# The front of a three-stage kernel reordered: later loads for the late weights, and another order of the two batches

## The chip, the cores and the metric

One Trainium2 chip, all 8 NeuronCores. Every core runs the same program on its own two batch entries (of 16) and exchanges nothing. The metric is the device time of the slowest core, in microseconds (us). Three runs of the kernel before gave 192.53, 193.5 and 195.0 us, median 193.5.

## The reference

Ids go in, a residual stream of width 192 comes out, through three layers:

```python
# layer 1: features of a token: table rows, rows by variable id, running counts over the sequence
valid = (has_int > 0) & (token_ids not in (0, 1, 2));  tok_log_v = tok_log * valid
prev_count = cumsum(valid) - valid;  prev_logsum = cumsum(tok_log_v) - tok_log_v
fam_pc = cumsum(fam_onehot * valid) - ...      # 16 families, counts and log sums
g_pc   = cumsum(group_onehot * valid) - ...    # 32 groups, counts and log sums
feat = concat(table values, variable values, 11 running features)        # 37 wide
h = scale * (gelu(layernorm(feat) @ W1 + b1) @ W2 + b2)                   # 192 wide
# layer 2: a selective scan over the sequence, on layernorm(h)
# layer 3: a feed-forward with weights clipped and rounded to 4 bits, on layernorm(h)
```

In what follows the front is layer 1 and what layer 2 computes ahead of its first scan.

## The kernel before

A core holds two batch entries of 512 tokens, each as four tiles of 128 tokens on the partitions. The order of the instructions on each engine is written out by hand: each engine's block ends its setup with one loop over a list of steps, each a function and a batch, and the engines meet at semaphores.

SyncE issues the loads in the order of lines 401 to 431: token ids, variable ids of batch 0 (broadcast to 128 partitions, 256 KB), the variables' integers (`vint`), variable ids of batch 1, the weights of layer 1, scales, `w2raw` (576 KB), projection weights, `wdtp`, `abias`, `d_row`, `rms_row`, `wraw_lo` and `wraw_hi` (384 and 192 KB, the first feed-forward weight), `aa` rows, biases. GpSimd (POOL) gathers the token table with indirect DMAs, four for a batch entry (L452), those of batch 1 behind three masks (`before`, `shift`, `edge`, L464 to L466), and computes the reciprocal deviations in two instructions (L476, L478). 

Through the front, batch 0 and batch 1 do the same in turn. TensorE looks up the variables by a one-hot matmul (L1204, 8 for a batch); VectorE (DVE) forms the values to be counted (`running`, L883 to L893), once the gathers have landed; TensorE makes the running sums (`running_sums`, L1214 to L1221); DVE forms `features` (L911 to L927) and `statistics_of_features` (L866, L870); POOL the reciprocal deviation; DVE `normalize_features` (L937); TensorE turns it (L1239), ScalarE (ACT) copies it (L598), TensorE multiplies by `W1` (`hidden`, L1245), ACT applies the gelu (L604), TensorE multiplies by `W2` (`embed`, L1250). `turn_x` of batch 0 comes behind `embed` of batch 1 in TensorE's list, and all of layer 2's setup behind that. The first scan (L1081) ends the front. `keep_clock(n)` (L1196) issues n matmuls of 128 x 256 whose results nobody reads; they stand in TensorE's list where it would sit idle.

`scale_weight(0)` on DVE, which needs `wraw_lo` and `wraw_hi`, stands ahead of `normalize_features(1)`. ACT loads its function table for the gelu at the start and changes it before the softplus of layer 2.

## Time and profile before

| | us |
|---|---|
| the three runs | 192.53, 193.5, 195.0 |
| the profiled execution's own time | 194.2 |
| its spans, core 0 to core 7 | 189.1, 190.6, 188.9, 186.9, 192.4, 185.9, 190.3, 189.9 |
| core 4, last gather issued to its data in use | 12.65 to 22.0 |
| core 4, start of the first scan | 61.10 |

A span goes from a core's first instruction to its last; the time is 1.8 us over the longest span. The profile page is that of core 4, the slowest. All times within an execution count from the core's own start. PEclk is the clock that TensorE was granted, 1.00 for 2.4 GHz and 0.50 for 1.2 GHz.

### The profile page before, as it was taken

The numbers are of one execution on the slowest core, as the hardware profiler recorded it, in microseconds if no ns is written. First come the engines' busy times: TensorE is split into PE (matmuls) and PEld (weight loads), VectorE is DVE, ScalarE is ACT, GpSimd is POOL, SyncE is SP. The second block draws the span as 40 slices with busy tenths as digits, with TensorE's granted clock in tenths as the row PEclk, the third lists the DMA queues.
The fourth block names the chain that finished last, engine by engine and source line by source line (L and its number), as shares of the span: only waits on it lengthen the run. The fifth ranks groups of instructions, "written<-read, shape, count | busy, mean of one in ns | idle before, by whom it ended". The sixth has DMA issues, their size and how long they took to land.

```text
span 192.4 us, 2915 instructions; the slowest of 8 cores (185.9 to 192.4 us)
## 1 busy us (share of the span) xinstructions
PE 152.3 (79%) x1019; PEld 124.9 (65%) x1021; DVE 146.1 (76%) x329; ACT 107.5 (56%) x218; POOL 105.3 (55%) x92
## 2 busy tenths in 40 slices
PE   7299299998999598899829299586995988299971
PEld 5288185655679498789729199475784878177441
DVE  6424367779999999999932499996994983998294
ACT  2010104628997999989372043199699594015770
POOL 4880023330019999399999970599948409213000
PEclk9859759999999879999997958999998799969999
DMA  5667500000000000000000000000000000100102
GB/s 36 108 164 100 178 3 0 0 0 0 3 0 2 0 3 3 0 0 3 0 0 0 0 0 3 0 0 0 5 2 0 0 3 0 41 0 3 41 0 82
DMA packets 5538, 3.78 MB, mean 20 GB/s; under 512 B 2402, under 2 KB 4948, under 8 KB 5524
## 3 DMA queue, kind: packets, MB, share of 16 engines
q1 hardware_dynamic: 4980, 3.56, 8.5%
q0 software_dynamic: 256, 0.03, 0.5%
q8 instruction: 8, 0.13, 0.3%
q10 hardware_dynamic: 288, 0.01, 0.1%
q14 instruction: 6, 0.05, 0.1%
HBM read 2.81 MB, written 0.79 MB: 19 GB/s over the span
## 4 chain that ended last, share of the span: by engine, by line
PE 30%; ACT 20%; POOL 20%; DVE 14%; issue 8%; DMA 6%; POOLq 0%; DVEq 0%
POOL skip L532 7%; PE banks L1196 6%; PE banks L1330 5%; ACT prod L736 5%; ACT abar L726 5%; DMA feat<-in_tok_table,tok_sb 5%; PE banks L1353 4%; DVE e L1081 4%; POOL feat L452 3%; POOL w L350 3%; DVE acc L1100 2%; POOL w L354 2%; PE banks L1214 2%; PE banks L1278 2%; PE banks L1375 1%
## 5 line engine op out<-in xcount | busy, mean ns | idle before, releaser
L1330 PE MATMUL banks<-bidiag,w 128*128 128x129 f32 (+1 forms) x384 | 54.2, 297 | 13.3 <-DVE e L1081 9.4
L1330 PEld LDWEIGHTS banks<-bidiag,w 128*128 128x128 f32 x384 | 50.4, 210 | 15.6 <-DVE e L1081 9.3
L1081 DVE TENSOR_TENSOR_SCAN e<-banks,abar 128x512 f32<-128x512 f32 x48 | 56.1, 1207 | 5.3 <-PE banks L1330 5.3
L350 POOL TENSOR_TENSOR w<-s,bc 128x1024 f32<-128x1024 f32 x15 | 29.5, 1965 | 13.5 <-DVE s L1005 13.5
L726 ACT ACTIVATE abar<-xT_lo,abias_lo 128x512 f32<-128x512 f32 x32 | 22.6, 734 | 20.7 <-DVE e L1081 20.6
L1353 PE MATMUL banks<-ident,e 128*128 128x128 f32 x192 | 28.7, 300 | 5.9 <-DVE e L1081 3.8
L1353 PEld LDWEIGHTS banks<-ident,e 128*128 128x128 f32 x192 | 24.2, 155 | 8.8 <-issue 4.8
L532 POOL TENSOR_TENSOR skip<-skip,prod 128x768 f32<-128x768 f32 x12 | 21.8, 1814 | 13.7 <-ACT prod L736 13.3
L1100 DVE SCALAR_TENSOR_TENSOR acc<-banks,bc,acc 128x192 f32<-128x192 f32 x72 | 24.9, 408 | 5.1 <-PE banks L1353 5.0
L1196 PE MATMUL banks<-up 128*128 128x256 bf16 x120 | 18.4, 303 | 1.4 <-DVE wx_hi L835 1.4
L476 POOL TENSOR_SCALAR rstd<-mv 128x4 f32<-128x4 f32 x5 | 2.0, 402 | 29.2 <-DVE mv L870 29.2
L736 ACT ACTIVATE prod<-banks,bc 128x192 f32<-128x192 f32 x48 | 15.5, 430 | 3.4 <-POOL skip L532 3.1
L1196 PEld LDWEIGHTS banks<-up 128*128 128x128 bf16 x120 | 12.7, 110 | 6.5 <-issue 2.6
L354 POOL TENSOR_TENSOR w<-s,bc 128x512 f32<-128x512 f32 x15 | 16.5, 1098 | 0.0
L726 ACT ACTIVATE abar<-lndT_hi,abias_hi 128x512 f32<-128x512 f32 x16 | 11.6, 726 | 2.2 <-DVE e L1081 2.1
L452 POOL DMA_INDIRECT feat<-in_tok_table,tok_sb x8 | 8.0, 994 | 3.6 <-issue 2.0
L1196 PE MATMUL banks<-wq_lo 128*128 128x256 bf16 x63 | 8.5, 290 | 0.0
L1100 DVE SCALAR_TENSOR_TENSOR acc<-banks,bc,skip 128x192 f32<-128x192 f32 x8 | 2.9, 407 | 6.6 <-POOL skip L523 5.2
L548 POOL TENSOR_TENSOR xsum<-acc,down_bias 128x768 f32<-128x768 f32 x2 | 3.6, 1807 | 7.7 <-DVE acc L1100 7.7
L1196 PEld LDWEIGHTS banks<-wq_lo 128*128 128x128 bf16 x63 | 6.5, 105 | 1.1
L1375 PE MATMUL banks<-xqT,wq_hi 64*128 64x256 bf16 (+1 forms) x18 | 5.7, 315 | 1.8 <-ACT xqT L742 1.7
L808 ACT ACTIVATE rstd<-mv 128x2 f32<-128x2 f32 x2 | 0.4, 203 | 11.7 <-DVE mv L1147 11.7
(217 smaller groups left out, 248.8 us busy)
## 6 DMA issues: line engine op xcount, KB each, us to landing
out_h<-xn SPq DMA_DIRECT2D x4, 192.0 KB, 2.0
w2raw<-in_ffn_w2T SPq DMA_DIRECT2D x1, 576.0 KB
vid_b<-in_var_ids SPq DMA_DIRECT2D x2, 256.0 KB, 5.6
wraw_lo<-in_ffn_w1T SPq DMA_DIRECT2D x1, 384.0 KB, 7.0
aa_row<-in_alpha_a SPq DMA_DIRECT2D x1, 384.0 KB, 6.6
wraw_hi<-in_ffn_w1T SPq DMA_DIRECT2D x1, 192.0 KB, 9.1
feat<-in_tok_table,tok_sb POOLq DMA_INDIRECT x8, 3.9
aw_row<-in_alpha_w SPq DMA_DIRECT2D x1, 96.0 KB
```

The costliest lines, as they stand in the source:

```text
L350: first = eng.tensor_tensor(w[:, slot, :, 0:2, :], s[b][:, :, 0:P].unsqueeze(2).broadcast_to([P, JB, 2, P]), of_states.broadcast_to([P, JB ...
L354: return eng.tensor_tensor(w[:, slot, :, 2, :].rearrange("p j (a d) -> p j a d", a=2), s[b][:, :, P:D].unsqueeze(2).broadcast_to([P, JB, 2 ...
L452: pool.indirect_dma_start(out=feat[b][:, j, 0:NT], out_offset=None, in_=tok_table, in_offset=bass.IndirectOffsetOnAxis(ap=tok_sb[:, b * JB ...
L532: pool.tensor_tensor(skip[b][:, :, :], skip[b][:, :, :], prod[:, nn, :, :], ALU.add).then_inc(prod_added, 1)
L726: nc.scalar.activation(abar[:, tile % AR, :], src[:, :], ACT.Tanh, bias=bias, scale=-0.5).then_inc(a_ready, 1)
L736: last = nc.scalar.mul(prod[:, nn, j, :], e_ps[:, j, nn * D:(nn + 1) * D], bc[b][:, j, n:n + 1])
L1081: nc.vector.tensor_tensor_scan(e[:, tile % ER, :], v_ps[:, tile % VR, :], abar[:, tile % AR, :], 0.0, ALU.add, ALU.mult).then_inc(scan_don ...
L1100: nc.vector.scalar_tensor_tensor(acc[b][:, j, :], e_ps[:, j, nn * D:(nn + 1) * D], bc[b][:, j, n:n + 1], so_far[:, j, :], ALU.mult, ALU.ad ...
L1196: nc.tensor.matmul(v_ps[:, bank, 0:2 * P], idle[:, 0:P], idle[:, 0:2 * P], start=True, stop=True)
L1330: last = nc.tensor.matmul(v_ps[:, tile % VR, j * P:j * P + cols], w[:, group % WR, j, r, :], bidiag[:, 0:cols], start=(j == 0), stop=(j == ...
L1353: last = nc.tensor.transpose(dst, e[:, (TG * group + r) % ER, j * P:(j + 1) * P], ident[:, :])
L1375: return nc.tensor.matmul(dst, wq1_hi[:, c * P:(c + 1) * P], xqT[0:DH, 1, tokens], start=False, stop=True)
```

## The change

It touches only the front:

- SyncE: `vint` goes ahead of the two 256 KB id loads. `w2raw` leaves its place behind `aw2_row`, and `aw2_row` counts on another semaphore. SyncE waits for the gathers of batch 1 and only then issues `wraw_lo`, `wraw_hi`, `d_row`, `rms_row`, `w2raw` and what follows.
- POOL: the three masks come ahead of the gathers, and the gathers of both batches follow each other. POOL no longer computes the reciprocal deviation of batch 0's features.
- DVE: the tile of the idle matmuls and the three masks' tiles are cleared first. `running(1)` moves from behind `features(0)` to behind `normalize_features(0)`. The bias sum becomes a step of its own behind `statistics_of_features(0)`.
- ACT: it loads the table with logarithm and exponential first, computes batch 0's reciprocal deviation with them (two activations), copies the spread scales, and then loads the gelu's table.
- TensorE: `running_sums(1)` moves behind `hidden(0)`. The idle matmuls: 28 for 6 ahead of `running_sums(0)`; 16 for 8+2+4 between the running sums and `turn_xhat(0)`; 20 more between `embed(0)` and `turn_xhat(1)`; the 7 between `hidden(0)` and `embed(0)` are gone.

```diff
--- before.py
+++ after.py
@@ -323,7 +323,7 @@
         stored = sem("stored")
 
         TOWER_LOADS, ATTN_LOADS, FFN_LOADS = 7, 10, 4
-        BLANKS = 4 + 7 + 2 * BATCH
+        SUM_BLANKS, WDTP_BLANK, BLANKS = 4, 5, 4 + 7 + 2 * BATCH
         POOL_IDS, POOL_CUM, POOL_ALL = 2 + BATCH, 5 + BATCH, 9 + BATCH
 
         def after(eng, semaphore, value):
@@ -399,8 +399,8 @@
                 sp.dma_start(dst, src).then_inc(arrived, 16)
 
             load(tok_sb[:, :], tok_ids, k_tok)
+            load(vint[:, :], var_int, k_var)
             load(vid_b[0][:, :], var_ids[0:1, :].broadcast_to([NV, S]), vid_in[0])
-            load(vint[:, :], var_int, k_var)
             load(vid_b[1][:, :], var_ids[1:2, :].broadcast_to([NV, S]), vid_in[1])
             load(w1_sb[:, :], W1, k_tower)
             load(gamma_sb[:, :], ln_gamma, k_tower)
@@ -410,21 +410,22 @@
             load(w2_sb[H:H + 1, :], b2, k_tower)
             load(scale_sb[:, :], tok_scale[0:1, :].broadcast_to([H + 1, 1]), k_tower)
             load(aw1_col[:, :], alpha_w1_col, k_ffn_col)
-            load(aw2_row[:, :], alpha_w2[0:1, :].broadcast_to([P, D]), k_down_load)
-            load(w2raw[:, :, :], ffn_w2T.rearrange("(c p) d -> p c d", p=P), k_down_load)
+            load(aw2_row[:, :], alpha_w2[0:1, :].broadcast_to([P, D]), k_ffn_col)
             load(wx_lo[:, 0:2 * N], W_bc[0:P, :], k_attn)
             load(wx_hi[:, 0:2 * N], W_bc[P:D, :], k_attn)
             load(wx_lo[:, 2 * N:2 * N + R], W_dt[0:P, :], k_attn)
             load(wx_hi[:, 2 * N:2 * N + R], W_dt[P:D, :], k_attn)
-            sp.wait_ge(k_blank, 1)
+            sp.wait_ge(k_blank, WDTP_BLANK)
             load(wdtp[2 * N:2 * N + R, :], W_dtp, k_attn)
             load(wdtp[XR:XR + 1, :], b_dt, k_attn)
             load(abias_lo[:, :], A_log_lo, k_attn)
             load(abias_hi[:, :], A_log_hi, k_attn)
+            sp.wait_ge(gathered[LAST], 16 * JB)
+            load(wraw_lo[:, :], ffn_w1T[0:P, :], k_up_load)
+            load(wraw_hi[:, :], ffn_w1T[P:D, :], k_up_load)
             load(d_row[:, :], D_param[0:1, :].broadcast_to([P, D]), k_attn)
             load(rms_row[:, :], rms_scale[0:1, :].broadcast_to([P, D]), k_attn)
-            load(wraw_lo[:, :], ffn_w1T[0:P, :], k_up_load)
-            load(wraw_hi[:, :], ffn_w1T[P:D, :], k_up_load)
+            load(w2raw[:, :, :], ffn_w2T.rearrange("(c p) d -> p c d", p=P), k_down_load)
             load(aa1_row[:, :], alpha_a1[0:1, :].broadcast_to([P, D]), k_ffn_load)
             load(aa2_row[:, :], alpha_a2[0:1, :].broadcast_to([P, FF]), k_ffn_load)
             load(up_bias[:, :], ffn_b1, k_ffn_load)
@@ -458,13 +459,14 @@
             iota(col_id[:, :], [[1, NG]], 0)
             for b in range(BATCH):
                 iota(feat[b][:, :, VW + NT], [[P, JB]], 1)
-            pool.wait_ge(k_tok, 16)
-            gather(0)
-            pool.wait_ge(k_blank, BLANKS)
+            pool.wait_ge(k_blank, SUM_BLANKS)
             select_where(before[:, :], P, 0, 1.0, op=ALU.is_ge)
             select_where(shift[:, :], P, 1, 1.0)
             select_where(edge[:, :], P, -(P - 1), 1.0)
+            pool.wait_ge(k_tok, 16)
+            gather(0)
             gather(1)
+            pool.wait_ge(k_blank, BLANKS)
             select_where(ident[:, :], P, 0, 1.0)
             select_where(ident_bf[:, :], P, 0, 1.0)
             select_where(bidiag[:, :], P + 1, 0, 1.0)
@@ -495,7 +497,7 @@
                 pool.wait_ge(skip_done, 2 * b + 1)
                 pool.tensor_tensor(skip[b][:, :, :], skip[b][:, :, :], h0[b][:, :, :], ALU.add).then_inc(skip_done, 1)
 
-            for step, b in ((rstd_of_features, 0), (rstd_of_features, 1), (rstd_of_h0, 0), (rstd_of_h0, 1)):
+            for step, b in ((rstd_of_features, 1), (rstd_of_h0, 0), (rstd_of_h0, 1)):
                 step(b)
 
             def build_w(group):
@@ -585,7 +587,7 @@
 
             load(var_table[:, 0:NF], fam_onehot, k_var)
             load(var_table[:, NF:VW], var_cols, k_var)
-            nc.scalar.preload_act_table_set("gelu_and_others")
+            nc.scalar.preload_act_table_set("natural_log_exp_and_others")
 
             def copy_variables(b):
                 act.wait_ge(var_mm, b + 1)
@@ -613,6 +615,13 @@
                 act.wait_ge(k_spread_mm, 1)
                 nc.scalar.copy(inv_w1_row[:, 0:S], v_ps[:, 2, :])
                 nc.scalar.copy(inv_w1_row[:, S:FF], side[:, 0:FF - S]).then_inc(k_spread, 1)
+
+            def rstd_of_features(b):
+
+                act.wait_ge(stat1_done, 2)
+                nc.scalar.activation(rstd1[b][:, :], mv1[b][:, :, 1], ACT.Ln, bias=LN_EPS).then_inc(rstd1_done, 1)
+                act.wait_ge(rstd1_done, 1)
+                nc.scalar.activation(rstd1[b][:, :], rstd1[b][:, :], ACT.Exp, scale=-0.5).then_inc(rstd1_done, 1)
 
             def copy_h0(b):
                 for a in range(2):
@@ -705,7 +714,8 @@
                 act.wait_ge(lndT_mm, 2 * b + 1)
                 nc.scalar.copy(lndT_lo[b][:, :], turned(b, 0)).then_inc(lndT_done, 1)
 
-            for step, b in ((copy_variables, 0), (copy_variables, 1), (copy_alpha, 0), (copy_xhatT, 0), (hidden, 0), (copy_h0, 0),
+            for step, b in ((copy_variables, 0), (copy_variables, 1), (rstd_of_features, 0), (copy_alpha, 0),
+                            (load_gelu, 0), (copy_xhatT, 0), (hidden, 0), (copy_h0, 0),
                             (copy_xhatT, 1), (hidden, 1), (load_logarithms, 0), (copy_h0, 1), (copy_xT, 0), (copy_dtbc, 0),
                             (softplus, 0), (softplus_log, 0), (copy_xT, 1), (sum_squares, 0), (rms_of_delta, 0), (copy_dtbc, 1),
                             (clamp, 0), (copy_xsum, 0), (softplus, 1), (square_root, 0), (softplus_log, 1), (copy_xsum, 1), (load_gelu, 0), (copy_lndT, 0)):
@@ -834,12 +844,13 @@
             def blank(tile, value):
                 nc.vector.memset(tile, value).then_inc(k_blank, 1)
 
+            blank(busy[:, :], 0.0)
+            for tile in (before, shift, edge):
+                blank(tile[:, :], 0.0)
             blank(wdtp[0:XR, :], 0.0)
-            blank(busy[:, :], 0.0)
             blank(wx_lo[:, 2 * N + R:XR], 0.0)
             blank(wx_hi[:, 2 * N + R:XR], 0.0)
-            for tile, value in ((before, 0.0), (ones, 1.0), (shift, 0.0), (edge, 0.0), (ident, 0.0), (bidiag, 0.0),
-                                (ident_bf, 0.0)):
+            for tile, value in ((ones, 1.0), (ident, 0.0), (bidiag, 0.0), (ident_bf, 0.0)):
                 blank(tile[:, :], value)
             for b in range(BATCH):
                 blank(hidT[b][H:H + 1, :], 1.0)
@@ -900,6 +911,8 @@
                 dve.wait_ge(k_tower, 16 * TOWER_LOADS)
                 nc.vector.tensor_scalar(w1g[:, :], w1_sb[:, :], gamma_sb[:, 0:1], None, ALU.mult)
                 nc.vector.tensor_scalar(w2_sb[:, :], w2_sb[:, :], scale_sb[:, 0:1], None, ALU.mult)
+
+            def fold_bias(_):
                 dve.wait_ge(k_bias, 1)
                 nc.vector.tensor_tensor(bias1[:, :], v_ps[0:H, 0, 0:1], b1_sb[:, :], ALU.add).then_inc(k_made, 1)
 
@@ -1023,11 +1036,10 @@
                 dve.wait_ge(k_ffn_step, prepared[0])
 
             def invert_alpha_w1(_):
-                dve.wait_ge(k_ffn_col, 16)
+                dve.wait_ge(k_ffn_col, 32)
                 nc.vector.reciprocal(inv_w1_col[:, :], aw1_col[:, :]).then_inc(k_inverse, 1)
 
             def invert_alpha_w2(_):
-                dve.wait_ge(k_down_load, 32)
                 nc.vector.reciprocal(raw2_row[:, :], aw2_row[:, :]).then_inc(k_inverse, 1)
 
             def ffn_scales(_):
@@ -1048,6 +1060,7 @@
 
                 if part == 2:
                     dve.wait_ge(k_inverse, 2)
+                    dve.wait_ge(k_down_load, 16)
                     inverse = raw2_row[:, :].unsqueeze(1).broadcast_to([P, FC, D])
                 else:
                     dve.wait_ge(k_up_load, 32)
@@ -1063,9 +1076,9 @@
                 nc.vector.tensor_scalar(quantized, raw[part], MAGIC, MAGIC, ALU.add, ALU.subtract).then_inc(k_ffn, 1)
 
 
-            for step, b in ((pick_variables, 0), (pick_variables, 1), (running, 0), (fold_weights, 0), (invert_alpha_w1, 0),
-                            (features, 0), (running, 1), (statistics_of_features, 0), (invert_alpha_w2, 0),
-                            (normalize_features, 0), (features, 1), (statistics_of_features, 1), (scale_weight, 0),
+            for step, b in ((pick_variables, 0), (pick_variables, 1), (running, 0), (invert_alpha_w1, 0), (fold_weights, 0),
+                            (features, 0), (statistics_of_features, 0), (fold_bias, 0), (normalize_features, 0),
+                            (running, 1), (invert_alpha_w2, 0), (features, 1), (statistics_of_features, 1), (scale_weight, 0),
                             (normalize_features, 1), (statistics_h0, 0), (clip_weight, 0), (round_weight, 0),
                             (normalize_h0, 0), (scale_weight, 1), (copy_xT_hi, 0), (statistics_h0, 1), (clip_weight, 1),
                             (round_weight, 1), (normalize_h0, 1), (scale_weight, 2), (copy_xT_hi, 1), (softplus, 0),
@@ -1302,11 +1315,11 @@
                                                    ident[:, :])
                     last.then_inc(lndT_mm, 1)
 
-            pe.wait_ge(k_blank, 2)
+            pe.wait_ge(k_blank, 1)
             keep_clock(24)
-            for step, b in ((variables, 0), (variables, 1), (keep_clock, 6), (running_sums, 0), (keep_clock, 8),
-                            (spread_alpha, 0), (keep_clock, 2), (running_sums, 1),
-                            (keep_clock, 4), (turn_xhat, 0), (keep_clock, 6), (hidden, 0), (keep_clock, 7), (embed, 0),
+            for step, b in ((variables, 0), (variables, 1), (keep_clock, 28), (running_sums, 0),
+                            (spread_alpha, 0), (keep_clock, 16), (turn_xhat, 0), (keep_clock, 6), (hidden, 0),
+                            (running_sums, 1), (embed, 0), (keep_clock, 20),
                             (turn_xhat, 1), (keep_clock, 5), (hidden, 1), (keep_clock, 7), (embed, 1), (turn_x, 0),
                             (keep_clock, 4), (project, 0), (keep_clock, 5), (project_delta, 0), (keep_clock, 5),
                             (turn_x, 1), (keep_clock, 5), (project, 1), (add_neighbours, 0),
```

## Rows read from the trace of the kernel before

**Rows 1.** The page's head: span of core 4, and of the fastest core
```profile
span 192.4 us, 2915 instructions; the slowest of 8 cores (185.9 to 192.4 us)
```

**Rows 2.** Chain of waits of core 4, start us, us, what, 12 to 62 us
```profile
12.65 9.32 DMA feat<-in_tok_table,tok_sb
...
23.15 3.69 PE banks L1214 x8
...
27.11 0.44 PE banks L1221 x2
...
30.44 0.82 POOL rstd L476
...
32.45 0.94 DVE xhat L937 x4
...
35.86 0.87 PE banks L1196 x7
36.73 1.47 PE banks L1250 x8
...
58.20 1.97 PE banks L1196 x18
...
61.10 1.23 DVE e L1081
```

**Rows 3.** Chain of waits of core 5, the fastest core
```profile
12.30 1.28 PE banks L1196 x6
13.58 1.97 PE banks L1214 x8
...
15.70 0.22 PE banks L1221 x2
...
31.52 1.47 PE banks L1250 x8
...
55.88 1.23 DVE e L1081
```

**Rows 4.** Chain of waits of core 7
```profile
6.99 6.04 DMA feat<-in_tok_table,tok_sb
```

**Rows 5.** The gathers' tile on core 4, first 30 us
```profile
DMA to landing us min/median/max: 2.9/3.9/4.4
```

**Rows 6.** DMA issues of core 4, KB each, median us to landing
```profile
vid_b<-in_var_ids SPq DMA_DIRECT2D x2, 256.0 KB, 5.6
```

**Rows 7.** Instructions of core 4 in order: start us, us, engine, line
```profile
1.18 0.42 SPq L399 DMA_DIRECT2D vid_b<-in_var_ids  x1
...
6.86 0.94 POOL L452 DMA_INDIRECT feat<-in_tok_table,tok_sb  x1 [0.30 <-issue]
...
9.19 3.65 PE L1204 MATMUL banks<-var_table,lndT_hi 128*128 128x68 f32 x16 [3.44 <-DVE lndT_hi L875]
```

**Rows 8.** The same of core 1
```profile
8.00 3.14 PE L1204 MATMUL banks<-var_table,lndT_hi 128*128 128x68 f32 x16 [2.00 <-issue]
```

**Rows 9.** Stretches of core 4: busy us by engine, PEclk, DMA share, GB/s
```profile
9.00:10.00 1.00, 0.81 (x4) 0.84 (x5) 0.52 (x3) 0.00 (x0) 0.86 (x1) 0.50 0.49 70
14.00:15.00 1.00, 1.00 (x3) 0.59 (x3) 0.00 (x0) 0.00 (x0) 0.69 (x3) 0.56 0.30 52
```

**Rows 10.** ScalarE on core 4 in order of time
```profile
19.17 0.58 ACT L614 COPY inv_w_row<-banks 128x512 f32<-128x512 f32 x1 [5.84 <-PE banks L1233]
19.65 0.38 ACT L615 COPY inv_w_row<-banks 128x256 f32<-128x256 f32 x1
...
48.65 0.21 ACT L662 ACTIVATE rrms<-sumsq 128x4 f32<-128x4 f32 x1
...
57.43 1.28 ACT L610 ACT_TABLE_LOAD   x1
58.72 0.58 ACT L706 COPY xT_lo<-banks 128x512 f32<-128x512 f32 x1
```

**Rows 11.** DMA issues of core 3, KB each, us to landing
```profile
wraw_hi<-in_ffn_w1T SPq DMA_DIRECT2D x1, 192.0 KB, 9.7
```

## The prediction

> **What bounds the kernel now.** I read the page's head first, for the spans [rows 1]: 192.4 us on core 4 and 185.9 on the fastest core. The chain of waits of core 4 [rows 2] then shows where its front goes: the last gather of batch 1 is issued at 12.65 and its data are waited for 9.32 us; the running sums of batch 1 follow at 23.15 and take 3.69; the last idle matmuls ahead of `embed(1)` start at 35.86, `embed(1)` ends at 36.73 + 1.47 = 38.20, and the first scan starts at 61.10. The chain of the fastest core [rows 3] has no such wait: its first scan starts at 55.88. Two distances are the same in both. From the end of `embed(1)` to the first scan it is 61.10 - 38.20 = 22.90 on core 4 and 55.88 - 32.99 = 22.89 on core 5. From the first scan to the end it is 131.3 and 130.0. So what the front does to the end of `embed(1)`, it does to the time, and everything is counted to that point, E. The profiled execution took 194.2, 1.8 over its longest span: time = E + 22.9 + 131.3 + 1.8 = E + 156.0. It lies 0.7 above the median of the runs, 193.5, and I take 0.7 off each sum at its end.
>
> **The change, part by part.** Call R the end of `running_sums(0)`. Before, core 5 has R = 15.92 and E = 32.99 [rows 3]: E = R + 17.1.
>
> *The new order behind R.* Batch 0 now goes first. Features and statistics of a batch take 30.44 - 27.55 = 2.9, up to the start of POOL's reciprocal deviation; POOL's two instructions take until 32.45, 2.0 [rows 2]. ACT does it by two activations of 0.21 [rows 10], 0.45 with their handover: a gain of 1.55 for batch 0, while batch 1 keeps POOL's 2.0. From the start of the normalization to the end of the hidden matmuls is 35.86 - 32.45 = 3.4 [rows 2]. So `hidden(0)` would end at R + 2.9 + 0.45 + 3.4 = R + 6.75. ACT, however, now copies the spread scales behind the deviation, 20.03 - 19.17 = 0.86, and loads the gelu's table, 1.28 [rows 10], before it can copy `xhatT(0)`: it is free at R + 3.35 + 2.14 = R + 5.5, where normalization (0.94) and turning would have been done at about R + 5.0. That adds 0.55: R + 7.3. In the row the copy behind a table load starts as the load ends (58.71, 58.72). The Trainium skill, "ScalarE: Activation LUTs", What ACT_TABLE_LOAD costs, gives 1.38 us more for a drain; no such gap stands in this trace, and by the page the sum would be up to 1.4 later.
>
> `running(1)` waits on DVE behind `normalize_features(0)`; its instructions take 23.15 - 22.00 = 1.15 and end at about R + 5.5, so it is TensorE's order, `running_sums(1)` behind `hidden(0)`, that decides: the sums start at R + 7.3, where before they started at 19.31 on core 5, R + 3.4. At full clock they take 15.92 - 13.58 = 2.35 [rows 3], until R + 9.65. From their end to E it is 38.20 - 27.55 = 10.65 [rows 2] with nothing else in the way. E = R + 20.3, 3.2 more than before for the same R. This is the price of the change; it must be earned ahead of R.
>
> *What comes ahead of R.* R is the later of two things plus 2.35. One is the gathers of batch 0. Their last is issued at 6.86 [rows 7]; the masks now ahead of them (0.8 on POOL) run while POOL waits for the token ids, whose gather starts at 2.83, so they cost nothing; without that cover they would cost their 0.8. A gather lands 2.9 to 4.4 after its issue [rows 5], but 6.04 on core 7, where `w2raw` was issued next to it [rows 4]. With `w2raw` gone I take 3.9: landed at 10.8, `running(0)` done at 11.9. The other is TensorE: 16 variable matmuls, then 28 idle ones, which cannot be cut short. The variable ids' landing, 5.6 [rows 6], counts from 1.18 + 0.47, since `vint` is now issued first: 7.25, and the matmuls start at 7.8 with the one-hot. Before, they started at 9.19 on core 4 [rows 7]. At full clock they take 2.0 and 28 idle ones 28 x 0.109 = 3.1 [rows 2]. That is TensorE free at about 12.1 on a core that starts at 7.0, and R = 14.4.
>
> *The clock.* Core 1 was idle for 2.0 ahead of its variable matmuls, and they took 3.14 [rows 8]; on core 4, after 3.4, they took 3.65, at a granted 0.50, 1.2 GHz, and the clock came back between 14 and 15 [rows 7, 9], about 5.3 after they began. The new gap, from the end of the 24 idle matmuls near 5.5 to 7.8 on a core whose ids land late, is 2.3. I take it that the slowest core still falls: matmuls until 7.8 + 3.5 = 11.3, low clock until 7.8 + 5.3 = 13.1, in which 8 of the 28 idle matmuls run at 1.28 / 6 = 0.213 [rows 3], and 20 more at 0.109, until 15.2. R = 15.2 + 2.35 = 17.5, E = 37.85, against 38.20 before. The bounds are no fall at all (R = 14.4) and low clock for all 28 (R = 11.3 + 6.0 + 2.35 = 19.6, E = 39.9).
>
> *The gathers of batch 1* are issued up to 0.8 earlier, since they need no restart behind the masks. At 11.9 + 4.4 = 16.3 they have landed, and are needed at R + 4.3. The 9.32 us wait disappears on every core.
>
> *The late loads.* SyncE now waits until about 16 and issues `wraw_lo` and `wraw_hi` next. The longest landing is 9.7 [rows 11]: 17 + 9.7 = 26.7. `scale_weight(0)` stands ahead of `normalize_features(1)` on DVE, needs 0.93 and is hidden behind POOL's 2.0 as long as it starts by R + 13.7, which is 28.1 at the earliest R. `w2raw`, the rows for the skip and the scales land at most some 13 later than now, near 30 to 35; `project(0)` needs `d_row` and `rms_row` at E + 1.4 and `scale_weight(2)` comes past 40. All cost nothing; if that cover went, each microsecond late would be one of time.
>
> *The sum:* E 0.35 earlier, 193.85 against the profiled 194.2, thus **193.2** as a median. The wait for the gathers is gone, and what is late next is TensorE's own list.
>
> **The rivals.**
>
> (a) *Full clock.* With `vint` early, no core's gap reaches 2 us, or the clock comes back sooner; R = 14.4 on the slowest core, E = 34.7, time 190.7, as a median **190.1**. For it: core 5's matmuls, after a longer gap, started at full clock. Against it: 8 cores must all do it. If gathers land in 2.9 and the ids early, R = 13.4 and the time is 189.1, the far end.
>
> (b) *A second fall, slower than before.* `embed(0)` follows `running_sums(1)` and ends at R + 11.1; 20 idle matmuls cover until R + 13.3; batch 1 reaches `turn_xhat(1)` at R + 9.65 + 2.9 + 2.0 + 0.94 = R + 15.5. TensorE is idle for 2.2, as long as the gap of 2.0 behind which core 1 fell [rows 8]. At half clock, what lies on the path up to E and just behind it (hidden 1.04, embed 1.47, turning, projecting) takes twice as long: 2 to 3 lost. On a core with R = 17.5 that is 195.9 to 196.9, as a median **195.2 to 196.2**. It decides from the point where the gap is long enough for the clock to fall.
>
> (c) *The loads never held the gathers up.* The gathers of batch 0 land at 13.03 as on core 7 [rows 4], those of batch 1 as late as 22. Then R = 13.03 + 1.15 + 2.35 = 16.5, E = 36.9, and batch 1's counts, ready at 23.15, are just in time for R + 7.3 = 23.8: **192.2** as a median if the clock holds, and no run reaches (a). The rule that speaks for it: by the Trainium skill, "DMA: Bandwidth & Descriptors", Queues, rings and completion order, a DMA engine takes turns between queues packet by packet, so a backlog on SyncE's queue need not hold up POOL's. The 9.32 and 6.04 us beside 2.9 at the least speak for the other reading.
>
> **How the numbers follow.** The forecast (first fall, no second) has 0.40, (a) 0.30, (b) 0.18, (c) 0.08; 0.04 is left for loads that come late or something unseen. The range is **189.4 to 196.0**: it holds (a) but for its far end, (c), the forecast and the lower part of (b). Two per cent is about what a measurement of this kernel can tell from no change, 189.6 and 197.4 here. Faster by more needs the far end of (a): 0.17. Slower by more needs (b) with the low clock for all 28, or a late load on top: 0.07. Within: 0.76.
>
> **What would show it.** Right: no wait for a gather behind 17; the loads' wait nowhere on the chain; ACT's copy of `xhatT(0)` starting as the table load ends; `running_sums(1)` starting as `hidden(0)` ends, near R + 7.3; E - R near 20.3; first scan 22.9 behind E. The clock: PEclk 0.5 near 9 to 13 on the slowest core, 1.00 around R + 16; a fall there shows (b). Wrong: E - R under 19 or over 21; a scan-to-end distance other than 130 to 132, since nothing behind the first scan is touched; DVE idle for `wraw` ahead of `scale_weight(0)`.

## The result and the profile after

The changed kernel takes 198.86 us (median of 10 runs, 196.58 to 199.84); the kernel before took 194.48 beside it (10 runs, 192.53 to 196.58). The ratio is 1.0207, 95% interval 1.0141 to 1.0273: slower, above the range of 189.4 to 196.0. In some executions of every kernel the cores of one die run longer at a lower granted clock: the ratios, the median cores and what the slowest core stands above them leave those executions out, and in the profiled one, where die 0 is such a die, I read the effect of the change on die 1.

Spans and mean granted clock of the changed kernel's cores (profiled execution, 200.83 us), and its page's head:

```profile
core 2: 199.0 us, clock 0.885
...
core 4: 190.3 us, clock 0.926
core 5: 190.1 us, clock 0.916
...
die 0 (median of its cores): 194.8 us, clock 0.912
die 1 (median of its cores): 190.2 us, clock 0.921
span 199.0 us, 2991 instructions; the slowest of 8 cores (188.9 to 199.0 us)
```

On die 1, the chain of waits of core 5, from the running sums of batch 0 to `embed(1)` (start us, us, what), answers to [rows 3]:

```profile
11.81 1.92 PE banks L1227 x8
...
13.88 0.24 PE banks L1234 x2
...
16.95 0.22 ACT rstd L622
...
17.18 0.21 ACT rstd L624
17.39 0.47 ACT inv_w_row L616
17.87 0.28 ACT inv_w_row L617
...
18.16 0.94 ACT L612
...
19.45 0.59 ACT xhatT L600
...
20.18 1.04 PE banks L1258 x2
21.22 1.88 PE banks L1227 x8
...
29.40 0.64 PE banks L1252 x4
...
31.83 1.54 PE banks L1209 x7
33.37 2.56 PE banks L1263 x8
```

R is 14.12, where 15.92 stood before. No gather is waited for behind it: the 9.32 us of [rows 2] are gone on every core. ScalarE's roots, scales, table load and copy follow each other as written down; `hidden(0)` ends at 21.22 = R + 7.10 and `running_sums(1)` starts that moment. The new thing stands at the end: `embed(1)` took 1.47 before and takes 2.56.

Stretches of the same core (busy us of PE, PEld, DVE, ACT and POOL, then PEclk, DMA share, GB/s) show why:

```profile
26.00:27.00 1.00, 1.00 (x10) 0.69 (x8) 1.00 (x5) 0.00 (x0) 0.63 (x1) 1.00 0.00 0
27.00:28.00 1.00, 0.06 (x1) 0.00 (x0) 0.12 (x1) 0.00 (x0) 0.92 (x2) 1.00 0.00 0
...
29.00:30.00 1.00, 0.60 (x6) 0.58 (x7) 1.00 (x5) 0.00 (x0) 0.00 (x0) 1.00 0.00 0
...
31.00:32.00 1.00, 1.00 (x4) 0.23 (x3) 0.80 (x2) 0.14 (x1) 0.92 (x2) 0.93 0.00 0
32.00:34.00 2.00, 2.00 (x10) 1.69 (x9) 1.25 (x5) 1.83 (x2) 0.71 (x1) 0.50 0.00 0
34.00:36.00 2.00, 2.00 (x9) 1.91 (x8) 0.86 (x1) 0.51 (x2) 0.00 (x0) 0.50 0.00 0
36.00:38.00 2.00, 2.00 (x11) 1.67 (x10) 0.26 (x1) 1.04 (x2) 0.00 (x0) 0.50 0.00 0
```

The 20 idle matmuls end at 27.06; TensorE then stands still for 2.34 us until `turn_xhat(1)`, and from just before 32 its clock is at 0.50 (1.2 GHz), for 6.8 us. This is rival (b). Seven of the eight cores show it, and all eight of a_idle6 below, with the same gap of 2.34 us. Core 4 escaped, and has the undisturbed distances, E - R = 34.19 - 14.15 = 20.04 and 22.90 from E to its first scan (chain of core 4):

```profile
13.91 0.24 PE banks L1234 x2
...
32.72 1.47 PE banks L1263 x8
...
57.09 1.22 DVE e L1094
```

On core 5, E - R is 35.93 - 14.12 = 21.81 and the scan comes 24.1 behind E: 1.8 + 1.2 = 3.0 us lost to the fall. It cost as much on cores 1 and 7, where the low clock also lasted 6.8 us; on cores 0, 2, 3 and 6 it lasted 10.2 us, and the first scan came 4.2 to 5.0 us later behind R than on core 4. Core 4 gained nothing by its escape in this execution: from its first scan to its end it took 133.2 us, where core 5 took 130.1.

There is a second thing, unforeseen. Instructions of core 2, the slowest, in order (idle time ahead of each and what ended it in brackets):

```profile
8.43 2.46 PE L1209 MATMUL banks<-up 128*128 128x256 bf16 x21
...
11.88 0.27 PE L1209 MATMUL banks<-up 128*128 128x256 bf16 x1 [0.46 <-issue]
...
13.29 0.23 ACT L595 COPY feat<-banks 128x80 f32<-128x80 f32 x1 [10.35 <-remote]
...
13.84 0.38 DVE L900 TENSOR_TENSOR run<-feat,run 128x128 f32<-128x128 f32 x1 [3.38 <-issue]
13.98 0.37 PE L1209 MATMUL banks<-up 128*128 128x256 bf16 x1 [1.83 <-issue]
...
14.72 1.02 PE L1209 MATMUL banks<-up 128*128 128x256 bf16 x4 [0.37 <-issue]
```

TensorE's idle matmuls, which wait for nothing, come one at a time from 10.9 on; ScalarE's copy of the variables comes 4.7 us after the last variable matmul (8.60); VectorE stops in the middle of `running(0)`. All three go on together near 14.7. I call this the common stall. It was not all that held core 2 up. Within the pause, at 13.3, the granted clock fell to 0.50 and stayed there until 23.6, so that the running sums took 3.32 us, where core 5 needed 1.92:

```profile
15.74 3.32 PE banks L1227 x8
```

R is 19.76 here. Core 3 had nearly the same pause and kept its clock: its R is 17.00.

### The profile page after: what moved, and what is told of

Read it like the earlier page. It is cut to its first block, busy times and chain, and to the rows that moved or that the text cites. A ratio compares the mean times of both kernels' runs of the same rounds, so it can differ in the third digit from the quotient of the medians.

```text
span 199.0 us, 2991 instructions; the slowest of 8 cores (188.9 to 199.0 us)
## 1 busy us (share of the span) xinstructions
PE 162.2 (82%) x1056; PEld 130.9 (66%) x1058; DVE 146.1 (73%) x329; ACT 109.3 (55%) x221; POOL 104.0 (52%) x90
## 4 chain that ended last, share of the span: by engine, by line
PE 44%; ACT 19%; POOL 16%; DVE 12%; issue 7%; DVEq 0%; POOLq 0%
PE banks L1209 14%; POOL skip L534 7%; DVE e L1094 6%; ACT abar L736 5%; ACT prod L746 5%; PE banks L1366 4%; PE banks L1343 3%; POOL w L350 3%; PE banks L1227 3%; DVE acc L1113 2%; PE banks L1388 2%; PE banks L1387 2%; POOL w L354 2%; PE banks L1417 2%; PE banks L1291 2%
## 5 line engine op out<-in xcount | busy, mean ns | idle before, releaser
L1343 PE MATMUL banks<-bidiag,w 128*128 128x129 f32 (+1 forms) x384 | 51.5, 288 | 12.2 <-DVE e L1094 8.3
L1343 PEld LDWEIGHTS banks<-bidiag,w 128*128 128x128 f32 x384 | 47.9, 201 | 14.5 <-DVE e L1094 8.5
L1366 PE MATMUL banks<-ident,e 128*128 128x128 f32 x192 | 29.9, 310 | 5.9 <-DVE e L1094 3.8
L1366 PEld LDWEIGHTS banks<-ident,e 128*128 128x128 f32 x192 | 24.9, 160 | 9.4 <-issue 5.4
L534 POOL TENSOR_TENSOR skip<-skip,prod 128x768 f32<-128x768 f32 x12 | 21.8, 1814 | 13.7 <-ACT prod L746 13.3
L1209 PE MATMUL banks<-up 128*128 128x256 bf16 x157 | 24.8, 313 | 4.1 <-issue 2.9
L1209 PEld LDWEIGHTS banks<-up 128*128 128x128 bf16 x157 | 17.1, 111 | 11.3 <-issue 6.3
L746 ACT ACTIVATE prod<-banks,bc 128x192 f32<-128x192 f32 x48 | 15.5, 430 | 3.4 <-POOL skip L534 3.1
L1209 PE MATMUL banks<-wq_lo 128*128 128x256 bf16 x63 | 9.1, 301 | 0.0
L1388 PE MATMUL banks<-xqT,wq_hi 64*128 64x256 bf16 (+1 forms) x18 | 6.2, 347 | 1.8 <-ACT xqT L752 1.7
```

Source lines behind the costliest of these rows:

```text
L534: pool.tensor_tensor(skip[b][:, :, :], skip[b][:, :, :], prod[:, nn, :, :], ALU.add).then_inc(prod_added, 1)
L746: last = nc.scalar.mul(prod[:, nn, j, :], e_ps[:, j, nn * D:(nn + 1) * D], bc[b][:, j, n:n + 1])
L1209: nc.tensor.matmul(v_ps[:, bank, 0:2 * P], idle[:, 0:P], idle[:, 0:2 * P], start=True, stop=True)
L1343: last = nc.tensor.matmul(v_ps[:, tile % VR, j * P:j * P + cols], w[:, group % WR, j, r, :], bidiag[:, 0:cols], start=(j == 0), stop=(j == ...
L1366: last = nc.tensor.transpose(dst, e[:, (TG * group + r) % ER, j * P:(j + 1) * P], ident[:, :])
L1388: return nc.tensor.matmul(dst, wq1_hi[:, c * P:(c + 1) * P], xqT[0:DH, 1, tokens], start=False, stop=True)
```

## The experiments

Since a run's time is that of its slowest core, I also give the **median core**: the median span over all cores. For the kernel before it is 189.2 to 189.7 in four sessions, for the changed kernel 192.85. The second column of times, like all columns behind it, is of the executions that the ratios count. Such a time is the median core plus 1.8 plus what the slowest core stands above it: 2.0 to 2.2 in the kernel before, 4.1 in the changed one.

| kernel | time of all runs, us | time for the ratio | ratio to before, 95% | median core | slowest above it |
|---|---|---|---|---|---|
| changed | 198.86 | 198.78 | 1.0207 (1.0141 to 1.0273) | 192.85 | 4.1 |
| a_fill | 194.94 | 194.60 | 1.0066 (1.0005 to 1.0126) | 188.60 | 4.2 |
| a_idle6 | 197.80 | 197.80 | 1.0196 (1.0138 to 1.0255) | 193.50 | 2.5 |
| a_fill_idle6 | 194.57 | 192.55 | 0.9967 (0.9916 to 1.0017) | 188.90 | 1.9 |
| a_fill_inv | 194.10 | 193.79 | 1.0027 (0.9966 to 1.0088) | 189.65 | 2.3 |
| a_order | 195.72 | 194.38 | 1.0049 (1.0006 to 1.0092) | 189.20 | 3.4 |
| a_order_inv | 191.76 | 190.99 | 0.9852 (0.9771 to 0.9934) | 185.60 | 3.6 |
| order_inv_idle6 | 189.44 | 189.54 | 0.9840 (0.9765 to 0.9914) | 185.05 | 2.7 |
| b_order | 200.92 | 200.89 | 1.0376 (1.0273 to 1.0479) | 195.55 | 3.5 |
| b_order_fill | 200.17 | 196.03, one run | none | 193.10 | 1.1 |
| b_loads | 189.67 | 189.67 | 0.9807 (0.9752 to 0.9862) | 186.10 | 1.8 |
| bl_masks | 190.68 | 190.63 | 0.9881 (0.9735 to 1.0028) | 186.20 | 2.6 |
| bl_idle28 | 189.25 | 189.22 | 0.9807 (0.9662 to 0.9952) | 185.85 | 1.6 |
| bl_rstd | 190.93 | 189.93 | 0.9865 (0.9820 to 0.9911) | 186.65 | 1.5 |
| bl_rstd_inv | 189.32 | 189.23 | 0.9869 (0.9771 to 0.9967) | 185.50 | 1.9 |
| bl_rstd_inv6 | 190.11 | 189.87 | 0.9830 (0.9787 to 0.9874) | 185.45 | 2.6 |

### Fill the second gap: a_fill

```diff
-(running_sums, 1), (embed, 0), (keep_clock, 20),
+(running_sums, 1), (embed, 0), (keep_clock, 44),
```

> The changed kernel with 44 instead of 20 idle matmuls between embed(0) and turn_xhat(1), so that TensorE has work until batch 1's normalised features arrive. Theory 1 (the second fall of the clock is what the change costs): the gap of some 2.2 us behind the 20 idle matmuls is filled, the granted clock stays at 1.00 from 31 to 38 us, hidden(1) takes 1.04 us and embed(1) 1.47 us on every core, E - R returns to about 20.3 and E to scan to 22.9; the time is 2.5 to 4 us under the changed kernel's, 195 to 196. Theory 2 (the new order is dear by itself, whatever the clock): E stays within 0.5 us of the changed kernel's and the ratio to the kernel before stays at 1.02.

The ratio fell from 1.0207 to 1.0066. Chain and stretches of core 1:

```profile
24.67 4.80 PE banks L1209 x44
29.47 0.45 PE banks L1252 x4
...
32.58 1.47 PE banks L1263 x8
```

```profile
30.00:32.00 2.00, 1.79 (x11) 0.68 (x9) 1.57 (x7) 0.78 (x2) 1.23 (x2) 1.00 0.00 0
32.00:34.00 2.00, 2.00 (x15) 1.71 (x13) 1.45 (x5) 1.97 (x3) 0.51 (x1) 1.00 0.03 8
```

The idle matmuls end as `turn_xhat(1)` can start, no core's `embed(1)` ran at half clock, and E - R is 34.05 - 13.92 = 20.13 on this core. Theory 1 holds: 24 more matmuls that compute nothing take 192.8 - 188.6 = 4.2 us off the median core, more than the 2.5 to 4 expected. The same edit with 6 idle matmuls in the first place takes 193.5 - 188.9 = 4.6 off (a_idle6 and a_fill_idle6). The slowest core still stood 4.2 above the median one, so that the kernel was no faster than the one before.

### Idle matmuls behind the variables: a_idle6 and a_fill_idle6

```diff
-for step, b in ((variables, 0), (variables, 1), (keep_clock, 28), (running_sums, 0),
+for step, b in ((variables, 0), (variables, 1), (keep_clock, 6), (running_sums, 0),
```

> The changed kernel with the 6 idle matmuls of the kernel before, instead of 28, between the variables and running_sums(0). Theory (the 28 hold the clock up through the wait for the gathers of batch 0): TensorE idles for 4 to 5 us ahead of the running sums, the granted clock falls to 0.50 there on every core, spread_alpha, turn_xhat(0) and hidden(0) run at half clock, R comes 0.3 to 0.5 us later and E - R grows by 1 to 2 us; the time is 1 to 3 us above the changed kernel's. Rival (the 28 do nothing, or hold TensorE up themselves): ratio to the changed kernel 1.00 or under.

1.0196 against 1.0207: the time is the rival's. The mechanism of the theory did show on some cores. Between 13 and 15 us the granted clock was 0.50 to 0.68 on five of the eight and 1.00 on three; stretch of core 0, whose clock fell at 10.85, within a gap of 1.72 us ahead of the running sums:

```profile
13.00:15.00 2.00, 2.00 (x12) 1.83 (x10) 0.05 (x1) 0.00 (x0) 1.04 (x4) 0.68 0.06 2
```

The median core is 0.6 us longer, the time is not. The same edit on top of the filled gap:

> The changed kernel with 44 idle matmuls ahead of turn_xhat(1), and 6 instead of 28 behind the variables. Theory (idle matmuls ahead of running_sums(0) cost the slowest core, which meets stalls of all engines there): time 192 to 193, slowest core 2.5 us over the median core. Rival (they cost nothing): time 194 to 195.5 as with 28.

194.57 us over all runs, as the rival has it; but the executions that count for the ratio took 192.55, with the slowest core 1.9 above the median one, which is the theory. The ratio is 0.9967 beside 1.0066 with 28, and the intervals just overlap. In the five pairs of kernels that differ by the 28 or 6 idle matmuls alone (this one, the changed kernel, and three below) the ratio with 28 is higher by 1.0% here, 0.1 in the changed kernel, 0.1 in a_order_inv, 0.0 in bl_idle28 and 0.4 in bl_rstd_inv. No pair shows that the 28 gain anything; whether they cost something in this one is open. They do hold the clock up: between 9 and 20 us it fell on none of the cores of bl_rstd_inv and on six of its twin with 6, bl_rstd_inv6.

### The loads alone: b_loads

The kernel before with SyncE's new order, the wait on `gathered[LAST]` ahead of `wraw_lo`, and the counts of `k_ffn_col` and `k_down_load` that go with it (the edit in part: `vint` also goes ahead of the ids, and `w2raw` leaves its old place):

```diff
+sp.wait_ge(gathered[LAST], 16 * JB)
+load(wraw_lo[:, :], ffn_w1T[0:P, :], k_up_load)
+load(wraw_hi[:, :], ffn_w1T[P:D, :], k_up_load)
 load(d_row[:, :], D_param[0:1, :].broadcast_to([P, D]), k_attn)
 load(rms_row[:, :], rms_scale[0:1, :].broadcast_to([P, D]), k_attn)
-load(wraw_lo[:, :], ffn_w1T[0:P, :], k_up_load)
-load(wraw_hi[:, :], ffn_w1T[P:D, :], k_up_load)
+load(w2raw[:, :, :], ffn_w2T.rearrange("(c p) d -> p c d", p=P), k_down_load)
```

> The kernel before with only SyncE's list changed: the 128-partition weight loads of the late stages stand behind the gathers of batch 1, vid_b(0) behind vint. Theory (bulk loads held the gathers up): the landing of the gathers of batch 0 comes at 9.5 to 10.7 us instead of 11 to 12, the wait of 9.32 us on batch 1's gathers shrinks, R falls by 1 to 2 us where the clock stays up, and the time is 1 to 3 us under the kernel before's, ratio 0.985 to 0.995. Rival (the gathers were not held up): ratio 1.00 within 0.004, gathers landing as before.

189.67 us, ratio 0.9807: the gain is larger than expected, and 189.3 - 186.1 = 3.2 us of it are on the median core. `running(0)`, which needs the gathers of batch 0, starts at 9.4 to 10.3 on the eight cores, where it started at 10.1 to 13.1. Chain of core 3:

```profile
6.66 3.10 DMA feat<-in_tok_table,tok_sb
...
11.03 1.92 PE banks L1215 x8
...
13.10 0.22 PE banks L1222 x2
...
28.91 1.47 PE banks L1251 x8
```

Where core 7 waited 6.04 us for a gather [rows 4], this core waits 3.10, and its `wraw_lo` and `wraw_hi` land 2.7 and 5.0 us after their issue where they took 8.0 and 9.7 [rows 11]. E - R is 30.38 - 13.32 = 17.06 on this core, as before; on cores 4, 5 and 7 it is 1.1 to 1.7 more, since VectorE goes on only at 14.6 to 15.2 behind a matmul (L1226) that ended near 13.2 to 14. This one part of the change is 1.9% faster than the kernel before (interval 1.4 to 2.5) and nearly 4% faster than the changed kernel. It holds two moves, the late weights and `vint` ahead of the ids, which were not tried apart.

### The order of the batches: b_order, b_order_fill, a_order

b_order puts the new order alone into the kernel before:

```diff
-(features, 0), (running, 1), (statistics_of_features, 0), (invert_alpha_w2, 0), (normalize_features, 0),
+(features, 0), (statistics_of_features, 0), (invert_alpha_w2, 0), (normalize_features, 0), (running, 1),
...
-(keep_clock, 6), (running_sums, 0), (keep_clock, 8), (spread_alpha, 0), (keep_clock, 2), (running_sums, 1),
-(keep_clock, 4), (turn_xhat, 0), (keep_clock, 6), (hidden, 0), (keep_clock, 7), (embed, 0),
+(keep_clock, 28), (running_sums, 0), (spread_alpha, 0), (keep_clock, 16), (turn_xhat, 0), (keep_clock, 6), (hidden, 0),
+(running_sums, 1), (embed, 0), (keep_clock, 20),
```

> The kernel before with the new order of the batches on VectorE and TensorE alone (28, 16 and 20 idle matmuls as changed); loads, masks and GpSimd's reciprocal roots as before. Theory (the order costs 3 us wherever it stands, and the fall of the clock some 3 more): E - R is 21.5 to 22 before any fall, since GpSimd's roots come 1.5 us later than ScalarE's, and the time is 4 to 7 us above the kernel before, 198 to 201. Rival (with the late gathers of batch 1 the order is free, since running_sums(1) would wait anyway): E - R 18 to 19, time within 1 us of the kernel before.

200.92 us, ratio 1.0376: as the theory said. The clock fell on all eight cores, five of them behind the gap of 2.3 us ahead of `turn_xhat(1)`, three behind one of 1.6 ahead of `turn_xhat(0)`. Next the same with `(keep_clock, 41)` for the 20:

> The kernel before with the new order of the batches alone and 41 instead of 20 idle matmuls ahead of turn_xhat(1). Theory (of the 7.5 us of the order alone, the fall of the clock is 2.5 to 3 and the order with GpSimd's slower roots the rest): granted clock 1.00 from 36 to 45 us, E - R 20.9, time 197.5 to 198.5, ratio 1.02 to 1.025. Rival (the order itself is cheap, the clock is nearly all): time 195 or below.

The median core fell from 195.55 to 193.1 in the one execution that counts (192.75 over all four), by 2.4 to 2.8 us, a little under the theory's 3. On core 1, E - R is 37.21 - 16.30 = 20.9, as expected. So with GpSimd's roots the order costs 3.2 to 3.6 us over the kernel before (189.55). The runs spread from 196.03 to 200.88, and there is no ratio. With GpSimd's slower roots there is the other gap, ahead of `turn_xhat(0)`: in the profiled execution the clock fell behind that one on cores 2 and 4, and for 3.4 us on core 5. Stretches of core 4:

```profile
23.00:24.00 1.00, 0.34 (x4) 0.06 (x1) 0.78 (x2) 0.00 (x0) 0.94 (x1) 1.00 0.70 192
...
26.00:28.00 2.00, 1.90 (x6) 0.25 (x3) 0.04 (x1) 0.20 (x1) 0.00 (x0) 0.66 0.02 3
28.00:30.00 2.00, 2.00 (x5) 1.21 (x5) 0.00 (x0) 0.68 (x1) 0.00 (x0) 0.50 0.00 0
```

I had not foreseen that. Next comes the other way round, the changed kernel with the old order on both engines, and idle matmuls as in the kernel before around it (10, 4, 6 and 7); VectorE's part of the edit:

```diff
-(features, 0), (statistics_of_features, 0), (fold_bias, 0), (normalize_features, 0), (running, 1), (invert_alpha_w2, 0), (features, 1),
+(features, 0), (running, 1), (statistics_of_features, 0), (fold_bias, 0), (normalize_features, 0), (invert_alpha_w2, 0), (features, 1),
```

> The changed kernel with the old order of the batches in it: VectorE makes batch 1's counts right behind batch 0's features, and TensorE does running_sums(1) ahead of turn_xhat(0) with the idle matmuls of the kernel before around it; loads, masks, the reciprocal roots on ScalarE and the 28 idle matmuls stay as changed. Theory (the new order costs 3.2 us without a fall and some 3 more with it; everything else gains): R stays at 14 to 14.5 on undisturbed cores, E comes at R + 16.6 to 17.1, so at 31, and the time is 31 + 156.0 - 0.7 = 186 to 188, ratio to the kernel before 0.96 to 0.97. Rival (the loads or the masks are what costs, through late weights or stalls of all engines near 12 us): the time stays above 194, with the stalls still in the profile. Middle case: the clock falls in a gap of the old order too, E at 33 to 34, time 189 to 191.

195.72 us, ratio 1.0049: far from the 186 to 188 of the theory; the middle case was nearest, and too low as well. Chain of core 1, then its stretches:

```profile
19.46 1.26 DVE raw_row L1043
...
26.45 0.90 PE banks L1252 x4
...
31.92 2.56 PE banks L1263 x8
```

```profile
25.00:26.00 1.00, 0.00 (x0) 0.00 (x0) 0.53 (x3) 0.17 (x1) 0.36 (x1) 1.00 0.11 20
26.00:27.00 1.00, 0.55 (x4) 0.51 (x5) 1.00 (x5) 0.00 (x0) 0.00 (x0) 0.83 0.00 0
27.00:28.00 1.00, 1.00 (x7) 0.69 (x5) 0.96 (x7) 0.58 (x1) 0.06 (x1) 0.50 0.00 0
```

My edit had put `invert_alpha_w2` (L1043) behind the normalization, where nothing covers it. In the kernel before, it filled VectorE's wait for GpSimd's roots. It pushed batch 1 back by 1.26 us, TensorE's gap grew from 0.9 (b_loads) to 1.8 us, and the clock fell on all eight cores. E - R was 20.3. The two slowest cores, 6 and 7, were late by something else: their variable ids came late, their clock fell 0.5 us behind the gap of 2.4 us ahead of the variables' matmuls, and their R was near 19. It is the first fall that the prediction had reckoned with.

### The reciprocal: a_order_inv, a_fill_inv

```diff
-(invert_alpha_w2, 0), (features, 1), (statistics_of_features, 1), (scale_weight, 0),
+(features, 1), (statistics_of_features, 1), (scale_weight, 0), (invert_alpha_w2, 0),
```

> The changed kernel with the old order of the batches, and VectorE's reciprocal invert_alpha_w2 (1.26 us) moved from ahead of features(1) to behind scale_weight(0), where VectorE waits for batch 1's reciprocal roots. Theory (in the run with the old order the uncovered 1.26 us opened TensorE's gap ahead of turn_xhat(1) and let the clock fall): E - R comes down from 20.4 to about 16, the granted clock stays 1.00 from 26 to 35 us, undisturbed cores span 184 us, and the time is 190 or below, ratio 0.98 or below. Rival (the gap stays wide enough, or the reciprocal had cover already): E - R 18 or more, clock 0.50 in that stretch, time 194 to 196.

191.76 us, ratio 0.9852; E - R = 31.37 - 15.38 = 15.99 on core 1, and `embed(1)` took 1.47 on every core, which is the theory. The median core, 185.6, is 3.6 us below a_order's. The time is still over the 190 I expected, for the slowest core stood 3.6 above. That was core 6, whose variable ids landed 6.75 us after their issue, and whose clock fell in the gap of 3.58 us that this made (chain of core 6):

```profile
1.65 6.75 DMA vid_b<-in_var_ids
...
9.05 3.65 PE banks L1217 x16
```

On cores 3, 4 and 5 it fell at the same place, in the gap or up to 1.5 us behind it. The same move of the reciprocal in the new order, with 33 idle matmuls ahead of `turn_xhat(1)`:

> The changed kernel with 33 idle matmuls ahead of turn_xhat(1) and the same reciprocal moved behind scale_weight(0). Theory (of the 3 us that the new order costs, 1.26 are this reciprocal, which lost its cover when the reciprocal roots of batch 0 became fast): E - R falls from 20.1 to 18.8, undisturbed cores span 187 us, time 193.5 to 194, ratio 1.00. Rival (TensorE and ScalarE, not VectorE, set the pace of the new order): E - R stays at 20.1, or the clock falls in a gap behind the 33, time 195 or more.

The rival is right: E - R = 33.98 - 14.01 = 19.97 on core 4, against 20.13. In the new order VectorE waits for `running_sums(1)` on TensorE anyway and the reciprocal is hidden. The price of the order is TensorE's, as the prediction had it. Core 6 lost the clock behind the 33, after a gap of 0.85 us.

### Other parts, and a better kernel: bl_masks, bl_idle28, bl_rstd, bl_rstd_inv, order_inv_idle6, bl_rstd_inv6

All but order_inv_idle6 start from b_loads. bl_masks makes the three masks ahead of the gathers:

```diff
-pool.wait_ge(k_tok, 16)
-gather(0)
-pool.wait_ge(k_blank, BLANKS)
+pool.wait_ge(k_blank, SUM_BLANKS)
 select_where(before[:, :], P, 0, 1.0, op=ALU.is_ge)
 select_where(shift[:, :], P, 1, 1.0)
 select_where(edge[:, :], P, -(P - 1), 1.0)
+pool.wait_ge(k_tok, 16)
+gather(0)
 gather(1)
+pool.wait_ge(k_blank, BLANKS)
```

> The kernel before with the new load order, and the three masks before, shift and edge made ahead of the gathers of batch 0 instead of between the two batches' gathers. Theory (GpSimd waits for the token ids anyway, so the masks are free, and batch 1's gathers start 1 us earlier): R unchanged, ratio to the new load order alone 1.00 within 0.005. Rival (the masks push batch 0's gathers back, or earlier gathers of batch 1 run beside batch 0's): the counts of batch 0 start 0.5 to 1 us later, time 1 us up.

The median core is the same within 0.1; the time is 1 us up, as the rival had it, with overlapping intervals. No difference is shown.

bl_idle28: `(keep_clock, 6)` behind the variables becomes `(keep_clock, 28)`.

> The kernel before with the new load order, and 28 instead of 6 idle matmuls behind the variables. Theory (the first gap doesn't bring the clock down once the gathers come early, so the 28 are only in the way): R is later by 0.3 to 0.7 us on undisturbed cores (24 idle matmuls end at 11.8 us, counts are there at 10.9), time 0.5 to 1 us above the 189.7 of the new load order alone. Rival 1 (they hold the clock up on the slowest cores): 1 to 2 us below. Rival 2 (the stalls near 12 us catch TensorE inside the idle matmuls and cost it more there): 2 us or more above.

Equal to b_loads in ratio: none of the three prices. R is later on cores without a stall, 13.9 to 14.4 where it was 13.0 to 13.8, as the theory says.

bl_rstd: batch 0's roots by ScalarE's two activations, with `load_gelu` behind `copy_alpha`.

> The kernel before with the new load order and ScalarE's reciprocal roots for batch 0 alone; invert_alpha_w2 stays between the statistics and the normalisation of batch 0. Theory (the 1.26 us reciprocal fills the wait for the roots, so faster roots gain only 0.1 us): time within 0.5 us of the 189.7 of the load order alone. Rival (GpSimd's 1.35 us are on the path): 1 us under it; or, the gelu table load of 1.28 us delays xhatT(0): 1 us over it.

Median core 186.65 against 186.1, intervals of the ratio overlapping: the faster roots gained nothing in the time, as the theory says. In the profile E - R is 16.7 on seven cores, 0.4 under b_loads; so they gained little, and the table load costs nothing that shows. bl_rstd_inv adds the 28 and moves the reciprocal as above; bl_rstd_inv6 is that with 6; order_inv_idle6 is a_order_inv with 6.

> The kernel before with the new load order, 28 idle matmuls behind the variables, ScalarE's reciprocal roots for batch 0, and invert_alpha_w2 moved behind scale_weight(0); masks and the order of the batches as in the kernel before. Theory: R as with the 28 idle matmuls (13.7 to 15.5), E - R falls from 17.06 to 16.0, time 188 to 188.5, ratio to the kernel before 0.97. Rival (the earlier features of batch 1 open a gap on TensorE, as in the run with the old order, and the clock falls): time 190 or more.

> The changed kernel with the old order of the batches, invert_alpha_w2 behind scale_weight(0), and 6 instead of 28 idle matmuls behind the variables; beside its twin with 28 (191.76 us, slowest core 4.2 us above the median core). Theory (stalls of all engines up to 14.7 us cost TensorE more when it has idle matmuls to issue): the distance from the median core to the slowest falls to 2 to 2.5 us, time 189 to 190. Rival (the number of idle matmuls has no part in it): time 191 to 192 with the same distance.

> The kernel before with the new load order, ScalarE's reciprocal roots for batch 0, invert_alpha_w2 behind scale_weight(0), and the 6 idle matmuls of the kernel before. Theory (28 idle matmuls cost the slowest core): time 187.5 to 188.5, ratio 0.97. Rival (they cost nothing, or hold the clock up where the gathers are late): time 189 to 190, ratio 0.98.

189.32, 189.44 and 190.11 us. Moving the reciprocal is the one difference between bl_rstd_inv6 and bl_rstd: E - R falls from 16.7 to 16.3, the median core from 186.65 to 185.45. It does not show in the time, nor does the shortest median core, 185.05 in order_inv_idle6, and b_loads, the simplest, stays as good as any. Of the effect of 6 idle matmuls on the slowest core, order_inv_idle6 (2.7 above the median core against 3.6 with 28) spoke for it and bl_rstd_inv6 (2.6 against 1.9) against it.

### The common stall, and what makes the slowest core

In the kernel before, core 1 may show it: its VectorE stood 4.46 us with "issue" as the cause. From the changed kernel with its gap filled, core 7:

```profile
10.22 0.23 ACT L595 COPY feat<-banks 128x80 f32<-128x80 f32 x1 [7.29 <-PE banks L1217]
...
12.40 0.27 PE L1209 MATMUL banks<-up 128*128 128x256 bf16 x1 [1.02 <-issue]
...
13.87 0.27 PE L1209 MATMUL banks<-up 128*128 128x256 bf16 x1 [1.20 <-issue]
```

R was 18.4 there, and 13.9 on cores 0 and 1. The stall took 3.2 us; the rest is the clock, which fell at 15.5, behind the pauses, for 6.8 us. TensorE's own work, the 28 idle matmuls and the running sums behind them, was stretched in this way by 1.3 to 3.2 us on four cores in a_fill and on four in the changed kernel. With 6 idle matmuls TensorE's work was not stretched on any core of any profile; in b_loads it was VectorE that stood. The cause of the stall is open, and no kernel was run without GpSimd's gathers in that stretch.

The stall is not the only thing that makes a core the slowest. In the profiled executions of the changed kernel and of a_fill it was a core with the stall and a fall of the clock behind it, in a_fill_inv one with the stall alone. In a_order, a_order_inv, b_loads, bl_rstd and order_inv_idle6 it was a core on which the variable ids came late and the clock fell in or just behind the gap of 2.4 to 3.6 us ahead of the variables' matmuls. How much of the distance between the slowest and the median core each of them makes up was not isolated.

## Why the prediction was wrong, step by step

Forecast and result lie side by side in spans of a core:

| | forecast | measured |
|---|---|---|
| a core without any fall | 34.7 + 154.2 = 188.9 | 188.6 (median core, a_fill) |
| fall in the second gap | 0 | 4.2 |
| the slowest core above that | 3.15 (fall in the first gap, R 17.5 for 14.4) | 4.1 |
| around the span | 1.8 | 1.8 |
| to the median of the runs | -0.7 | |
| time | 193.2 | 198.8 |

- **The step that failed: that `turn_xhat(1)` would be met at full clock.** The prediction worked out the gap, R + 13.3 to R + 15.5, and it was 27.06 to 29.40 = R + 12.9 to R + 15.3. It compared it with the 2.00 us of core 1 [rows 8], behind which that core did fall, and still gave the fall 0.18. That row spoke for (b), and so did two that it did not use: on cores 3 and 6 of the kernel before, behind gaps of 2.57 and 2.56 us ahead of the same matmuls, the clock fell as well, just before TensorE resumed. Filling the gap took 4.2 us back, where (b) had priced 2 to 3: it reckoned the low clock up to E and just behind it, and on four cores the clock stayed down for 10.2 us, at 4.2 to 5.0 us a core.
- **The fall in the first gap did not come in the profiled execution, and that was no rule.** The variables' matmuls started at 6.6 to 7.1 and took 1.97 on all eight cores, as in rival (a). R on die 1 was 13.9 to 14.2 (forecast for a full clock: 14.4). In other kernels with the same instructions ahead of R it did come: on two cores of a_order and on four of a_order_inv, where core 6 had R near 18.8, between the forecast 17.5 and its upper bound, 19.6. The ids landed at 8.40 there, later than the forecast 7.25. The slowest core of the changed kernel's profile was late all the same, by the common stall and a fall of the clock behind it. The stall was no step of the prediction. The term of 3.15 for the slowest core was thus near the measured 4.1, but in this profile for another reason, by luck. The forecast also let the low clock end about 5.3 behind the start of the matmuls; its row of 0.56 between 14 and 15 gives 5.7.
- **The price of the order: 3.2 forecast; right.** E - R was 20.04 without a fall (20.3 forecast) and 17.06 in b_loads, 3.0; alone in the kernel before, with GpSimd's roots, 3.2 to 3.6 on the median core. `hidden(0)` ended at R + 7.1 (7.3), `running_sums(1)` at R + 9.35 (9.65).
- **The loads: right in direction, too small in what they brought.** The wait of 9.32 us vanished, gathers of batch 0 were in use at 9.7 to 10.75 (forecast landing 10.8), and b_loads showed 1.9% of gain, 3.7 us. The forecast had E only 0.35 earlier, since the price of the order and the assumed first fall used the rest up. The late loads cost nothing: on core 5 `scale_weight(0)` starts at 26.19 with no wait ahead. Rival (c), by which the loads never held the gathers up, gave 192.2. In this kernel the gathers were waited for 6.04 us beside the large loads and 3.10 without them. By the Trainium skill, "DMA: Bandwidth & Descriptors", Queues, rings and completion order, a DMA engine takes turns between queues packet by packet; in this case that did not keep the gathers from being late.
- **Masks at nothing: right** (bl_masks). **ScalarE's roots, 1.55 gained for batch 0:** on the chain of the new order they stand as forecast, 16.95 to 17.39 on core 5; what they gain there was not tried alone. In the old order they gain 0.4 (bl_rstd), since the reciprocal had filled that wait. **The table load:** on core 5 it runs from 18.16 for 1.28 and the copy starts at 19.45. The trace shows 0.01 us between them, and 0.02 between the copy ahead of the load and the load. By the Trainium skill, "ScalarE: Activation LUTs", What ACT_TABLE_LOAD costs, a drain of 1.38 us comes on top of the load; the trace does not agree.
- **First scan 22.9 behind E:** right without a fall, 24.1 on core 5 with one. Scan to end was 129.1 to 133.2 on the eight cores, outside the forecast 130 to 132 on two of them (4 and 7), though nothing was changed there. The distance is less fixed than the two rows of before made it look.

On the median core, one can go through the whole change: the loads -3.2 (b_loads, 186.1 for 189.3), all the rest without the second fall +2.5 (a_fill, 188.6), the second fall +4.2 (192.85), together +3.5. Of the +2.5 the order alone is 3.0 on the chain; the other parts were not all tried in this kernel.
